# Attention on latents, eight cores: three 64-column products a key block, value weights loaded once, new engine orders

### Which function is being tuned?

```python
# x: (1024, 512), 32 heads, NOPE = 128, ROPE = 64, V_DIM = 128, Q_LORA = 192, KV_LORA = 64
xn = layernorm(x)
q = rms_norm(xn @ wq_a.T, q_norm_w) @ wq_b.T          # per head: 128 nope, 64 rope
kv = xn @ wkv_a.T
kv_c, k_pe = kv[..., :64], rope(kv[..., 64:])
kv_up = rms_norm(kv_c, kv_norm_w) @ wkv_b.T           # per head: k_nope 128, v 128
scores = (q_nope . k_nope + rope(q_pe) . k_pe) / sqrt(192)
probs = softmax(causal(scores))
s = (probs . v).reshape(1024, 32 * 128) @ wo.T
g = silu(xn @ W_deq.T + bias)     # W_deq = (W_q - zeros) * scales * scale2 * mask
out = x + s * g
```

### Which lines change?

Each probability block had two products: high part with the 128 columns [latents high, latents low], and low part with the 64 columns of the high latents, the latter added to the first half of the sum. The two halves were then added by the value product, over 128 partitions, with the value weights held twice. Now three 64-column products are added in one PSUM sum; the attended rows are 64 columns wide, their transposes 64 partitions tall, and the value product runs over 64 partitions with the weights loaded once. The high products of up to four blocks come first and wait for the high parts alone; the low products follow behind a wait for the low parts. The lists of calls of all engines and of the DMA issues are in a new order.

```diff
-    o_row = [sb(f"o_row{i}", [P, 2 * KL]) for i in range(O_RING)]
-    o_t = [sb(f"o_t{i}", [P, NT, HPG, RG]) for i in range(2)]
+    o_row = [sb(f"o_row{i}", [P, KL]) for i in range(O_RING)]
+    o_t = [sb(f"o_t{i}", [KL, NT, HPG, RG]) for i in range(2)]
...
-            sp.dma_start(wv[hg % 2][:, :, :], wv_t[hg]).then_inc(wv_in[hg % 2], 16)
+            sp.dma_start(wv[hg % 2][0:KL, :, :], wv_t[hg]).then_inc(wv_in[hg % 2], 16)
...
-        load_key_weights(); load_x(0); load_own(); load_x(1); load_query_weights(); load_x(2); load_pack(0); load_x(3)
+        load_x(0); load_key_weights(); load_x(1); load_own(); load_x(2); load_x(3); load_query_weights(); load_own_tables()
...
-                mm = pe.matmul(dst[:, i * P:(i + 1) * P], wv[hg % 2][:, h, :], o_t[hg % 2][:, :, h, :],
+                mm = pe.matmul(dst[:, i * P:(i + 1) * P], wv[hg % 2][0:KL, h, :], o_t[hg % 2][:, :, h, :],
...
-                mm = pe.transpose(ps_pv[:, i * P:(i + 1) * P], o_row[u % O_RING][:, :], ident[:, :])
+                mm = pe.transpose(ps_pv[0:KL, i * P:(i + 1) * P], o_row[u % O_RING][:, :], ident[:, :])
...
-            for b in range(g + 1):
-                if b % 4 == 0:
-                    pe.wait_ge(pt_done, CHUNKS_BEFORE[u] + b // 4 + 1)
-                blk = slice(b * P, (b + 1) * P)
-
-                pe.matmul(ps_pv[:, 0:2 * KL], hi[:, blk], v_parts[:, b, :], start=b == 0, stop=False)
-                mm = pe.matmul(ps_pv[:, 0:KL], lo[:, blk], v_parts[:, b, 0:KL], start=False, stop=b == g)
+            for c in range(g // 4 + 1):
+                k, blocks = CHUNKS_BEFORE[u] + c, range(4 * c, min(4 * c + 4, g + 1))
+                pe.wait_ge(pt_hi, k + 1)
+                for b in blocks:
+                    blk = slice(b * P, (b + 1) * P)
+                    pe.matmul(ps_pv[:, 0:KL], hi[:, blk], v_parts[:, b, 0:KL], start=b == 0, stop=False)
+                    pe.matmul(ps_pv[:, 0:KL], hi[:, blk], v_parts[:, b, KL:2 * KL], start=False, stop=False)
+                pe.wait_ge(pt_done, k + 1)
+                for b in blocks:
+                    mm = pe.matmul(ps_pv[:, 0:KL], lo[:, b * P:(b + 1) * P], v_parts[:, b, 0:KL], start=False, stop=b == g)
             mm.then_inc(pv_ready, 1)
...
-        output_product(18); gate_product(); weighted_latents(31); output_product(19); attended_transposes(15)
...
+        gate_product(); prob_transposes(30); weighted_latents(29); output_product(16); prob_transposes(31)
...
             act.copy(o_t[hg % 2][:, low:high + 1:high - low, :, :].rearrange("p t h r -> p t (h r)"),
-                     ps_pv[:, 0:2 * P].rearrange("p (t c) -> p t c", t=2)).then_inc(ot_taken, 1)
+                     ps_pv[0:KL, 0:2 * P].rearrange("p (t c) -> p t c", t=2)).then_inc(ot_taken, 1)
...
-            act.activation(o_row[u % O_RING][:, :], ps_pv[:, 0:2 * KL], ACT.Copy,
+            act.activation(o_row[u % O_RING][:, :], ps_pv[:, 0:KL], ACT.Copy,
                            scale=row_rcp[:, u:u + 1]).then_inc(o_taken, 1)
...
-        gate_scaled(); round_output_weights(27); round_output_weights(28); round_output_weights(29); round_output_weights(30)
...
+        masked_scores(31); row_reciprocal(31); round_output_weights(24); prob_rests(30); gate_scaled()
+        round_output_weights(25); prob_rests(31); round_output_weights(26); round_output_weights(27); round_output_weights(28)
...
-        "wv_t": np.concatenate([wv_t, wv_t], axis=1),
+        "wv_t": wv_t,
```

More of the change, by code:

```diff
@@ L439, in stored @@
             sp.wait_ge(out_done, 32)
-        load_key_weights(); load_x(0); load_own(); load_x(1); load_query_weights(); load_x(2); load_pack(0); load_x(3)
[L442 to L445, removed]
+        load_x(0); load_key_weights(); load_x(1); load_own(); load_x(2); load_x(3); load_query_weights(); load_own_tables()
+        load_pack(0); load_pack(1); load_key_rope(0); load_pack(2); load_x(4); load_x_t(4); load_pack(3); load_x(5)
+        load_x_t(5); load_x_t(6); load_own_mask(); load_x(6); load_x(7); load_pack(4); load_x_t(7); load_key_rope(1)
+        load_pack(5); load_pack(6); load_gate_tables(); load_gate_zeros(); load_gate_weights(); load_gate_mask(); load_pack(7)
+        load_wv(0); load_wv(1); load_wo(0); load_wo(1); load_wv(2); load_wo(2); load_wo(3); load_gate_rows(); load_wo(4)
         load_wo(5); load_wo(6); load_wv(3); load_wo(7); store(0); store(1); stored()
@@ L648, in last_products @@
                 output_product(head, last_y[half], half_columns(half))
[L650 to L676, removed]
@@ L677, in _ @@
-        weighted_latents(28); output_product(15); value_products(5); prob_transposes(30); weighted_latents(29)
-        output_product(16); attended_transposes(14); output_product(17); prob_transposes(31); weighted_latents(30)
-        output_product(18); gate_product(); weighted_latents(31); output_product(19); attended_transposes(15)
-        output_product(20); output_product(21); value_products(6); output_product(22); output_product(23); value_products(7)
-        output_product(24); output_product(25); output_product(26); output_product(27); last_products(0); last_products(1)
+        warm_up(16); row_transposes(0); key_weight_transposes(); row_transposes(1); row_transposes(2); key_product(0)
@@ new lines, in _ @@
+        key_product(1); row_transposes(3); key_product(2); own_transposes(); key_product(3); own_products(); query_weights(0)
+        query_latent_transposes(); query_weights(1); queries(0); query_weights(2); queries(1); key_transposes(0)
+        query_transposes(0); queries(2); key_product(4); query_transposes(1); query_weights(3); key_product(5); scores(0)
+        query_transposes(2); key_product(6); scores(1); queries(3); scores(2); prob_transposes(0); query_weights(4)
+        key_product(7); prob_transposes(1); query_transposes(3); scores(3); weighted_latents(0); prob_transposes(2); scores(4)
@@ new lines, in _ @@
+        queries(4); scores(5); weighted_latents(1); prob_transposes(3); query_weights(5); key_transposes(1); scores(6)
+        attended_transposes(0); prob_transposes(4); query_transposes(4); weighted_latents(2); scores(7); scores(8)
+        weighted_latents(3); prob_transposes(5); queries(5); prob_transposes(6); attended_transposes(1); scores(9)
+        weighted_latents(4); query_weights(6); prob_transposes(7); weighted_latents(5); query_transposes(5); scores(10)
+        prob_transposes(8); attended_transposes(2); queries(6); weighted_latents(6); prob_transposes(9); scores(11)
@@ new lines, in _ @@
+        weighted_latents(7); query_weights(7); attended_transposes(3); scores(12); weighted_latents(8); prob_transposes(10)
+        weighted_latents(9); scores(13); query_transposes(6); prob_transposes(11); attended_transposes(4); scores(14)
+        weighted_latents(10); prob_transposes(12); weighted_latents(11); scores(15); attended_transposes(5); scores(16)
+        prob_transposes(13); queries(7); weighted_latents(12); prob_transposes(14); weighted_latents(13); scores(17)
+        scores(18); attended_transposes(6); query_transposes(7); weighted_latents(14); prob_transposes(15); scores(19)
@@ new lines, in _ @@
+        scores(20); value_products(0); prob_transposes(16); weighted_latents(15); scores(21); prob_transposes(17)
+        attended_transposes(7); scores(22); value_products(1); weighted_latents(16); scores(23); prob_transposes(18)
+        weighted_latents(17); output_product(0); prob_transposes(19); attended_transposes(8); scores(24); output_product(1)
+        value_products(2); scores(25); prob_transposes(20); weighted_latents(18); output_product(2); output_product(3)
+        weighted_latents(19); scores(26); prob_transposes(21); attended_transposes(9); output_product(4); output_product(5)
@@ new lines, in _ @@
+        prob_transposes(22); weighted_latents(20); scores(27); output_product(6); value_products(3); weighted_latents(21)
+        scores(28); prob_transposes(23); attended_transposes(10); output_product(7); output_product(8); prob_transposes(24)
+        weighted_latents(22); scores(29); scores(30); weighted_latents(23); prob_transposes(25); attended_transposes(11)
+        output_product(9); output_product(10); weighted_latents(24); output_product(11); prob_transposes(26)
+        weighted_latents(25); output_product(12); value_products(4); attended_transposes(12); prob_transposes(27)
@@ new lines, in _ @@
+        weighted_latents(26); output_product(13); output_product(14); prob_transposes(28); weighted_latents(27)
+        output_product(15); value_products(5); attended_transposes(13); scores(31); prob_transposes(29); weighted_latents(28)
+        gate_product(); prob_transposes(30); weighted_latents(29); output_product(16); prob_transposes(31)
+        attended_transposes(14); output_product(17); weighted_latents(30); output_product(18); weighted_latents(31)
+        output_product(19); attended_transposes(15); output_product(20); output_product(21); value_products(6)
@@ L683, in _ @@
```

(100 more changed lines are left out.)

33 lines of the change are left out of this document (removed).

### Where does the old version spend its time?

How to read it: one execution, slowest core, us unless ns; L and a number is a source line. 1 busy time by engine, 2 the same in 40 slices (tenths; PEclk the granted TensorE clock), 3 DMA queues, 4 the chain that set the end, 5 groups by cost and what they waited for, 6 DMA issues and landing times.

```text
span 150.7 us, 3173 instructions; the slowest of 8 cores (148.1 to 150.7 us)
## 1 busy us (share of the span) xinstructions
PE 138.4 (92%) x1078; PEld 122.5 (81%) x1078; DVE 117.6 (78%) x285; ACT 99.3 (66%) x246; POOL 82.1 (54%) x85
## 2 busy tenths in 40 slices
PE   5579995999995799998999999999999999999991
PEld 5479985697974689988999999989888899848791
DVE  0370489997996698999898898897988898768953
ACT  3321775468889899989778877675588774812520
POOL 4000278093454560069994049868296398979940
PEclk9955999999999999999999999999999999999999
DMA  4999979998799990000000991515935520981002
GB/s 135 185 305 327 314 207 269 353 302 297 189 315 285 352 379 12 0 0 2 4 2 2 277 353 70 209 70 167 373 84 220 170 113 7 364 251 78 0 4 70
DMA packets 6640, 26.82 MB, mean 178 GB/s; under 512 B 736, under 2 KB 1248, under 8 KB 5088
## 3 DMA queue, kind: packets, MB, share of 16 engines
q1 hardware_dynamic: 6624, 26.61, 54.8%
HBM read 26.35 MB, written 0.26 MB: 177 GB/s over the span
## 4 chain that ended last, share of the span: by engine, by line
PE 64%; DVE 18%; issue 7%; DMA 4%; ACT 4%; SPq 1%; DVEq 0%; ACTq 0%
PE ps_t L562 9%; PE ps_y L452 5%; PE ps_pv L582 4%; DMA wv<-x 4%; PE ps_long L452 4%; PE ps_y L454 4%; PE ps_y L453 4%; PE ps_long L454 4%; PE ps_long L453 4%; PE ps_gap L501 4%; PE ps_pv L583 2%; PE ps_gap L509 2%; DVE x_t L926 2%; PE ps_long L595 2%; DVE b_hi L907 2%
## 5 line engine op out<-in xcount | busy, mean ns | idle before, releaser
L1121 POOL TENSOR_TENSOR wo_lo<-wo_raw,wo_hi 128x512 fp32r<-128x512 f32 x11 | 15.1, 1383 | 12.5 <-DVE wo_hi L922 12.5
L896 DVE TENSOR_TENSOR pt_lo_long<-ps_t,pt_hi_long 128x512 f16<-128x512 f32 (+3 forms) x32 | 17.4, 584 | 4.2 <-ACT pt_hi_long L750 4.1
L881 DVE CUSTOM_DVE_ANT_0 sm_long<-ps_long,causal 128x1024 f32<-128x1024 f32 (+3 forms) x16 | 16.2, 1015 | 1.7 <-PE ps_long L454 1.5
L1101 POOL TENSOR_TENSOR b_lo<-pack,b_hi 128x256 fp32r<-128x256 f32 x8 | 6.0, 753 | 20.7 <-ACT b_hi L713 20.4
L750 ACT CAST pt_hi_long<-ps_t 128x512 f16<-128x512 f32 (+3 forms) x32 | 14.6, 513 | 4.0 <-PE ps_t L562 3.7
L758 ACT ACTIVATE o_row<-ps_pv,row_rcp 128x128 f32<-128x128 f32 x32 | 12.0, 375 | 6.2 <-PE ps_pv L583 5.9
L739 ACT ACTIVATE p_long<-sm_long,row_min 128x1024 f32<-128x1024 f32 (+3 forms) x16 | 16.0, 999 | 0.0
L562 PE MATMUL ps_t<-ident,p_long 128*128 128x128 f32 x104 | 14.1, 273 | 0.0
L562 PEld LDWEIGHTS ps_t<-ident,p_long 128*128 128x128 f32 x104 | 12.0, 141 | 1.1
L452 PE MATMUL ps_long<-k_hi,q_hi 128*128 128x512 f32 (+2 forms) x32 | 12.4, 387 | 0.5 <-DVE row_min L881 0.5
L454 PE MATMUL ps_long<-k_hi,q_lo 128*128 128x512 f32 (+2 forms) x32 | 11.3, 353 | 0.0
(11 more groups left out here) (270 smaller groups left out, 449.0 us busy)
## 6 DMA issues: line engine op xcount, KB each, us to landing
wo_raw<-wo_t SPq DMA_DIRECT2D x8, 1024.0 KB, 5.8
pack<-q_pack SPq DMA_DIRECT2D x8, 768.0 KB, 10.5
wv<-wv_t SPq DMA_DIRECT2D x4, 512.0 KB, 8.9
wv<-x SPq DMA_DIRECT2D x4, 256.0 KB, 7.5
x_t<-x_cols SPq DMA_DIRECT2D x4, 256.0 KB, 11.4
wo_raw<-x SPq DMA_DIRECT2D x4, 256.0 KB, 7.3
wo_raw<-w_scale SPq DMA_DIRECT2D x1, 1024.0 KB, 7.8
wo_raw<-w_zero SPq DMA_DIRECT2D x1, 1024.0 KB, 11.3
```

The costliest lines, as they stand in the source:

```text
L881: dve.tensor_tensor_reduce(masked[:, 0:width], ps[:, start:start + width], causal[:, S - width:S], -SCALE, -MASKED, ALU.add, ALU.min, row_ ...
L896: dve.tensor_tensor(lo[:, cols], ps_t[k % 2][:, 0:width], hi[:, cols], ALU.subtract).then_inc(pt_done, 1)
L1121: pool.tensor_tensor(w_lo, w, f32(w_hi), ALU.subtract).then_inc(wo_done, 1)
```

### What were the times without the change?

| | before |
|---|---|
| time, median of 3 runs | 152.34 us (151.41 to 166.67) |
| profiled execution's own time | 152.52 us |
| span of its slowest core, core 1 | 150.7 us |
| spans of all eight cores | 148.1 to 150.7 us |
| TensorE (PE) busy | 138.4 us, 92% of the span |
| VectorE (DVE) busy | 117.6 us, 78% |
| ScalarE (ACT) busy | 99.3 us, 66% |
| GpSimd (POOL) busy | 82.1 us, 54% |
| DMA | 26.82 MB, 178 GB/s on average |
| chain that ended last | PE 64%, DVE 18%, issue 7%, DMA 4%, ACT 4% |

### What was expected?

TensorE was taken to bound the stretch where the change acts, with the time set by new orders where TensorE stands still: 152.3 - 1 (start) - 1.3 (end) = 150.0 us, range 146.5 to 153.5 us.

### Faster or slower?

Change in run time: -1.2%.

| | before | after |
|---|---|---|
| time, median of 4 runs | 153.11 us | 150.46 us |
| lowest | 151.41 us | 150.10 us |
| ratio, after to before | | 0.9876, 95% interval 0.9838 to 0.9913 |
| span of the slowest core | 150.7 us (clock 0.977) | 148.7 us (clock 0.989) |
| spans of cores at full clock (1.000), profiled execution | 148.3, 148.1 us (and 148.1 us at 0.998) | 147.3, 147.8, 147.9, 147.6 us |

Executions in which the cores of a die ran throughout at about 0.83 of the clock are left out of the ratios, and the median of the kernel before is then 152.3 us; that leaves all or nearly all of most kernels' runs, but only two of five of one experiment and one of eight of another.

What follows compares the result with a forecast made beforehand.

Steps and rivals of the forecast that it cites:

- three narrow products cost what two did: Weighted latents on TensorE: three narrow matmuls, 84 ns a block against about 85, over 144 blocks nothing won or lost.
- freed work of ScalarE: ScalarE evicts 64 instead of 128 columns 32 times, perhaps 50 ns each or 1.6 us, not on the path.
- The danger that a weight load can't hide behind a 27 ns matmul: Weighted latents: 42 ns per narrow matmul, 5.9 us more over 144 blocks, 158 us; slower by over 2% given 0.12.
- The step that the start, TensorE's gaps between 24 and 32 us, gives back about 1 us: TensorE busy 6.25 of 8 us from 24 to 32 us; new orders may give back about 1 us.
- the two reasons named: For the start's 1 us: starting the key rows first, and taking the first latents before their low parts.
- The step that of 4 us near the end, where the chain left TensorE, about 1.3 come back: From 137.7 to 141.8 us: gate product and gate scaling move ahead, about 1.3 of 4 us back.

### Why the prediction's number was right and its sum was not

The forecast was 150.0 us in a range of 146.5 to 153.5; 150.46 us was measured, a ratio of 0.9876. The sum took 2.3 us off the 152.3 us of before: 1 us from the start, 1.3 us from the end, nothing for the new computation. All three terms were off, and a fourth, the clock, was not in it; that they cancelled is luck.

**The main cause** is the pair of new orders, that of the loads and that of the engines. With both new orders and the old computation, the kernel took 149.66 us, a ratio of 0.9829 to the kernel before. On cores whose granted clock stayed full (mean 1.000) the median span was 148.25 us before and 146.0 us with the new orders alone. The engine orders win 1.3 of these 2.25 us between 38 and 52 us. There TensorE had waited for the second half of the key rows (0.9 us), probabilities (0.8 us) and attended rows (0.6 us); it was busy for 11.6 of the 14 us in each kernel with the old engine orders and for 12.9 us in each with the new, whatever the loads. The rest of the 2.25 us is not traced to one place. The new loads alone took 153.35 us (1.0083), and the changed kernel with its loads put back took 153.34 us (1.0094): on a core at full clock TensorE then stood for 6.1 of the first 16 us, where it had stood for 3.4 us before, and 30 of 32 cores met a stretch at 1.2 GHz. What the engine orders alone would take, with the old loads and the old computation, was not measured: taking off what the new computation costs, 0.9 to 2.1 us by the slowest cores, leaves an estimate of 151.1 to 152.4 us.

**The step that three narrow products cost what two did, with nothing won and nothing lost by the new computation.** For a block of 128 keys this nearly held: 88 ns against 85, or 144 x 3 ns = 0.4 us. The failed step is what the sum left out: halving the attended latents also makes the value products 64 partitions tall, and the halving was priced only as freed work of ScalarE (50 ns an eviction forecast, 55 ns measured, off the path as said). These products come in eight batches of eight passes, and each batch, set between instructions of 128 partitions, costs TensorE more: with the same neighbours 1.35 us against 0.98 us from the start of the product ahead to that of the product behind. That is 0.37 us where a float32 product follows and 0.29 us where a transpose or a float16 product follows; over the eight batches of the changed kernel it is 2.5 us. The computation alone, in the old orders, made the kernel 1.5% slower (154.41 us, 1.0153; full-clock cores 150.75 us, 2.5 us more), and with just the value products put back on 128 partitions the changed kernel's full-clock cores fell from 147.6 to 145.55 us, 2.05 us less. The whole new computation, put on top of the new orders, cost such a core 1.6 us. Where the difference between 1.6 to 2.05 us and the 2.5 us of the batches went is not shown.

The Trainium skill, "TensorEngine Tiling (Array Packing)", section Key Properties, says that changing the tiling mode drains TensorE. The trace fits that, if going from 128 to 64 partitions is such a change, which no run here tests: the passes inside a batch start 112 ns apart as before, and only the starts at its two edges are stretched (by 94 ns ahead of the first pass, 213 ns from its first pass to the second where it had been 110, 202 ns behind its last where it had been 31 or 112).

**The danger that a weight load can't hide behind a 27 ns matmul, which would have given 158 us.** It did not come: each 64-column product with weights of its own started 28 to 30 ns after the one ahead. The Trainium skill, "TensorE: Matmul & The Clock Gate", section Back-to-back issue gap, gives about 81 ns for a 128-column matmul in a stream of weight loads and matmuls. The trace of the kernel before differs: its 128-column float16 products, each with a weight load, took some 58 ns from start to start. The measurement decides.

**The step that the start, TensorE's gaps between 24 and 32 us, gives back about 1 us.** Right in its direction, less than half in its size, and elsewhere than named: the orders won 2.25 us on a core at full clock. The gap of 1.75 us from 24 to 32 us belonged to a core that had begun at the half clock; on a full-clock core (core 0) TensorE was busy for 7.73 of those 8 us before and 7.61 after. The gain measured lies behind it, at 38 to 52 us. Of the two reasons named, taking the first products of the attended sum before the low parts are there was worth 0.2 us or less: with that early start undone one run took 150.57 us, and full-clock cores 147.8 us against 147.6. The other, the loads, pays only together with the engine orders.

**What was not in the sum: the clock.** A core that spends a stretch at 1.2 GHz ends later, and the time is the slowest core's. Before, the cores with a mean clock of 0.989 or less had a median span of 149.9 us, those at full clock 148.25 us. There were 59 of 120 such cores before and 5 of 24 after; with the new engine and load orders together, over four kernels, 20 of 72. The slowest core stood 2.2 us above the full-clock median before (150.4 against 148.25 us) and 1.0 us after (148.6 against 147.6): 1.2 us of the change's gain. Only three executions stand behind the 1.0 us, in one of which the slowest core was itself at full clock; with the new orders and the old computation the same distance was 1.6 us. So the clock's share may be smaller than 1.2 us.

**The step that of 4 us near the end, where the chain left TensorE, about 1.3 come back.** The premise was false. The chain of waits passed through VectorE from 137.7 to 141.8 us, and that was read as TensorE standing still. TensorE's own timeline shows products until 141.5 us, and a wait of 0.24 us. About a quarter of a microsecond was there to win.

In sum, on the slowest core: orders -2.25, clock and spread of the cores -1.2, new computation +1.6, which makes -1.85 us; the slowest spans fell from 150.4 to 148.6 us.

### What carries over to other kernels?

When a chain leaves the fullest engine, look at that engine's own timeline before calling the stretch idle: the chain names who released last, not who stood. Halving a contraction is not free on TensorE when it puts 64-partition products between 128-partition ones; keep the shape (zeros in the upper half cost nothing here) or gather such products together, which was not tried here. The order of loads and the engines' orders are one decision: the new loads with the old engines were 0.8% slower than neither, and putting the old loads back under the new engines cost 2.9 us.

### What did the runs show that was not expected?

- A batch of 64-partition float32 products between 128-partition instructions: 0.29 to 0.37 us more than the same batch at 128 partitions, all of it at the edges. The attended transposes, whose weights went from 128 to 64 columns on all 128 partitions, show no such edge: starts 109 ns apart before and after.
- A float16 product of 64 columns with a weight load of its own starts every 28 to 30 ns, three or nine in a row at the same price as one between wider ones.
- The clock hangs on the order of loads and products together: 30 of 32 cores met the half clock (1.2 GHz) with the new engine orders and old loads, 59 of 120 before, 5 of 24 after. In the profiled executions of the changed kernel and of the new engine orders with the old sums or the old loads, no core met it between 17 and 60 us; with the old engine orders some met it at 22 to 30 us or at 46 to 51 us too. The changed kernel's TensorE was busy for 5.80 of the first 8 us and 7.73 of the next 8 on a core that stayed at full clock; with the loads put back a core whose clock was 0.58 from 8 to 16 us had been busy for 5.50 us and then 5.79. What exactly lets the clock fall is not settled by these runs: another core with those loads was busy for less still, 9.92 of the 16 us, and stayed at full clock.
